# A graph network's node pass with its last products in row form, and attention layers with longer softmax blocks

## Chip, cores and metric

The kernel runs on one core of a Trainium2 chip. The metric is the time of one execution on the device in microseconds (us), as the median of several runs. All data is fp32.

## What is computed

There are 100,000 nodes of 128 channels and 50,000 edges, sorted by destination. A layer norm with relu is followed by three layers of graph attention, then a second layer norm with relu and three layers of message passing, each part added to its input:

```python
h = relu(layernorm(x))
for m in range(3):              # edges, and one self loop for every node
    t = h @ Ws[m]
    e = leaky(t[src] @ a_src + t[dst] @ a_dst, 0.2)
    alpha = softmax of e over the edges of each destination (and its self loop)
    h = h + sigmoid(segment_sum(alpha * t[src], dst) + bias[m])
x = x + h
h = relu(layernorm(x))
for m in range(3):
    e = relu(concat(h[src], h[dst], e) @ We[m] + be[m])      # no e in the first
    h = relu(concat(h, segment_sum(e * w, dst)) @ Wn[m] + bn[m])
out = x + h
```

A node without incoming edges has only itself: its attention is 1, so h = h + sigmoid(h @ Ws[m] + bias[m]), and its message sum is 0, so h = relu(h @ Wn[m][0:128] + bn[m]).

## The kernel before

The **setup** loads the constants, builds index and mask records for the edges on VectorE, and stores them. In it SyncE's instructions load and store, TensorE turns `slots` and `wcol` (L444), and VectorE splits the biases into three bf16 parts and spreads them over `brow3` and `brow7` (L399 to L420), whose products with ones add a bias to a bank.

The **node pass** treats every node as if it had no edges. It goes over 196 groups of 4 x 128 nodes, fully written out. `unrolled()` takes, per engine, a list of (lag, function): at step s the function works on group s - lag, in the order of the list. So lists and lags set the order. A group passes two chains. The d chain enters by transposes (`enter`, bank 0), then three times: `product` (channels on the partitions, banks 2 to 4, L674), a sigmoid on ScalarE with the bias as a per-partition value (`gate`, L746), an addition on VectorE (`add`, L842) and transposes back to rows (`back`, banks 5 to 7, L684), which `rows_of` copies out (L856). After the third, VectorE adds the raw rows in place of copying (L859): `mid`. The z chain normalises `mid`, enters by bank 1 and does the same with `zproduct` (L693), `relu` on ScalarE (L757), `zback` (L703) and `zrows_of` (L869, L871). Both chains share the banks 2 to 7. The lags are

```python
LAG_P, LAG_B = [7, 9, 11], [9, 11, 13]
LAG_ZP, LAG_ZB = [23, 24, 25], [24, 25, 26]
```

In every fourth step VectorE also computes the scales of a layer norm (`scales`, `newton`) for four groups at once; `stats` gathers their moments.

Nodes with edges are then done again, and their rows overwritten: an edges pass, three **attention passes** and three net passes over 98 groups of 4 x 128 edges. In an attention pass `flat()` orders the steps, again by lags. GpSimd gathers the source rows into a ring (32 groups in layer 0), VectorE forms their dots with the attention vector (L1272). Seven groups make a block of the softmax: a chain of small operations on VectorE (L1172 to L1261) with TensorE's transposes between, which gives two columns of factors. ScalarE scales the gathered rows by the first (`scale`, L1561), VectorE adds the own rows by the second (`add_self`, L1281, four of 128x128), TensorE turns them (L1511), VectorE sums over edges with a scan (L1291), and a product with the weight follows (bias at L1518, product at L1521). The last pass ends with a layer norm, `normalise`, in blocks of seven groups too.

## Time and profile before

| | us |
|---|---|
| median of 3 runs (lowest to highest) | 5987.25 (5984.44 to 5992.86) |
| the profiled execution | 5985.62 |
| its span in the profile | 5982.7 |
| TensorE, VectorE, ScalarE, GpSimd busy | 5037.3, 4340.4, 3501.0, 3454.3 |
| setup ends, node pass starts | 53.47 |
| node pass ends, edges pass starts | 1896.31 |
| attention layer 0 starts | 2116.66 |
| net passes start | 3852 |

The busy times are sums over the span of engines that work side by side. A stage starts here where SyncE issues its first load. Outside the span lie 2.92 us of the profiled execution.

### The profile page before, as it was taken

How to read it: one execution, taken by the hardware profiler on the slowest of the kernel's cores; microseconds unless marked ns; L12 is line 12 of the kernel's file. 1: busy time of each engine (PE TensorE's matmuls, PEld its weight loads, DVE VectorE, ACT ScalarE, POOL GpSimd, SP SyncE). 2: the span in 40 equal slices, each digit the busy share in tenths (PEclk: the TensorE clock that was granted, in tenths of full speed). 3: DMA queues.
4: the chain of work that ended last, by engine and by line, in shares of the span. 5: the costliest groups of instructions: out<-in, count | busy, mean ns of one | idle time of the engine just before them, and what ended most of it. 6: DMA issues, size and time to landing. Idle time of an engine off the chain costs nothing. (4 is left out here: it accounts for less than half of the span.)

```text
span 5982.7 us, 100419 instructions
## 1 busy us (share of the span) xinstructions
PE 5037.3 (84%) x23800; PEld 3011.7 (50%) x23800; DVE 4340.4 (73%) x11925; ACT 3501.0 (59%) x7689; POOL 3454.3 (58%) x3533
## 2 busy tenths in 40 slices
PE   4999999999994768847774888799989997888785
PEld 2666666666662234424442444467656664433332
DVE  7988888888874989958885899666645555544453
ACT  4888888888874956645664576644434443222221
POOL 3544444444421647437773776177766655777777
PEclk9999999999997978877887899899999999988897
DMA  9999997777654957646664798689979985444442
GB/s 220 306 301 299 301 302 243 240 247 239 229 190 161 303 164 225 202 130 175 202 199 139 232 296 290 225 274 276 276 254 289 285 264 149 132 128 131 131 129 82
DMA packets 936669, 1325.02 MB, mean 221 GB/s; under 512 B 251064, under 2 KB 400941, under 8 KB 929739
## 3 DMA queue, kind: packets, MB, share of 16 engines
q1 hardware_dynamic: 723330, 1114.91, 56.2%
q0 software_dynamic: 112896, 202.19, 14.0%
q10 hardware_dynamic: 100016, 3.20, 1.3%
q8 instruction: 149, 2.44, 0.2%
q14 instruction: 278, 2.28, 0.1%
HBM read 674.27 MB, written 654.27 MB: 222 GB/s over the span
## 5 line engine op out<-in xcount | busy, mean ns | idle before, releaser
L1753 POOL DMA_INDIRECT n_xs<-table,look x1176 | 1115.8, 949 | 608.5 <-issue 321.6
L1443 POOL DMA_INDIRECT g_xs<-table,look x784 | 779.4, 994 | 453.7 <-issue 235.3
L1899 DVE TENSOR_TENSOR_SCAN n_dT<-n_km,n_dT,bank 128x512 f32<-128x512 uint8 x291 | 372.5, 1280 | 464.2 <-PE bank L1780 458.8
L630 POOL DMA_INDIRECT p_rows<-in_x_dram,dst_ix x392 | 391.4, 998 | 487.4 <-DMA raw_rows<-p_rows 266.3
L638 POOL DMA_INDIRECT table<-slot_pair,map_ix x392 | 396.4, 1011 | 455.3 <-ACT n_sg L746 247.8
L674 PE MATMUL bank<-n_xT,gat_w 128*128 128x512 f32 (+1 forms) x1176 | 545.4, 600 | 18.5 <-ACT n_xT L738 16.2
L693 PE MATMUL bank<-n_zT,wn 128*128 128x512 f32 (+1 forms) x1176 | 538.1, 593 | 6.6 <-ACT n_zT L738 6.6
L1765 POOL DMA_INDIRECT out_dram<-n_xn,n_row_of x392 | 385.5, 983 | 141.5 <-issue 117.9
L1561 ACT ACTIVATE g_xw<-g_xs,g_cols 128x128 f32<-128x128 f32 x1176 | 370.6, 386 | 77.6 <-PE bank L1511 50.2
L1881 ACT ACTIVATE n_xn<-bank 128x512 f32<-128x512 f32 x98 | 58.4, 596 | 606.1 <-DMA out_dram<-n_xn,n_row_of 606.1
L869 DVE COPY n_ro<-bank 128x512 f32<-128x512 f32 (+1 forms) x392 | 256.4, 685 | 197.7 <-PE bank L703 134.5
L1861 ACT ACTIVATE n_eT<-bank,edge_b 128x512 f32<-128x512 f32 x294 | 201.4, 685 | 331.9 <-PE bank L1800 331.8
L1934 DVE SCALAR_TENSOR_TENSOR n_oT<-bank,n_midT 128x512 f32<-128x512 f32 x98 | 67.8, 692 | 442.9 <-PE bank L1834 442.9
L1918 DVE TENSOR_TENSOR_SCAN n_aT<-n_km,n_aT,bank 128x512 f32<-128x512 uint8 x291 | 372.5, 1280 | 22.7 <-DVE bank L1912 11.8
L1272 DVE CUSTOM_DVE_ANT_0 g_junk<-g_xs,v_src 128x128 f32<-128x128 f32 x1176 | 270.7, 280 | 156.0 <-DMA g_xs<-table,look 155.5
L842 DVE TENSOR_TENSOR n_xT<-n_xT,n_sg 128x512 f32<-128x512 f32 (+1 forms) x588 | 369.5, 683 | 9.1 <-ACT n_sg L746 4.3
L1521 PE MATMUL bank<-gat_w,g_acc 128*128 128x128 f32 x2352 | 374.9, 307 | 0.0
L757 ACT ACTIVATE n_zT<-bank,node_b 128x512 f32<-128x512 f32 (+1 forms) x588 | 359.4, 674 | 22.0 <-PE bank L693 21.5
L1291 DVE TENSOR_TENSOR_SCAN g_acc<-g_gb,g_acc,bank 128x512 f32<-128x512 f32 x291 | 366.8, 1261 | 2.6 <-PE bank L1511 2.5
L746 ACT ACTIVATE n_sg<-bank,gat_b 128x512 f32<-128x512 f32 (+1 forms) x588 | 358.3, 674 | 5.9 <-PE bank L674 5.8
L703 PEld LDWEIGHTS bank<-ident,n_zT 128*128 128x128 f32 (+1 forms) x2352 | 271.3, 142 | 162.0 <-issue 159.3
L1521 PEld LDWEIGHTS bank<-gat_w,g_acc 128*128 128x128 f32 x2352 | 314.7, 208 | 74.1 <-issue 74.1
(278 smaller groups left out, 12515.0 us busy)
## 6 DMA issues: line engine op xcount, KB each, us to landing
table<-n_ro SPq DMA_DIRECT2D x768, 256.0 KB
g_gb<-decays SPq DMA_DIRECT2D x294, 256.0 KB
n_xd<-table SPq DMA_DIRECT2D x294, 256.0 KB
table<-g_xn SPq DMA_DIRECT2D x196, 256.0 KB, 3.9
g_xo<-table SPq DMA_DIRECT2D x196, 256.0 KB
n_nb<-norm_floats SPq DMA_DIRECT2D x196, 256.0 KB
edge_feats<-n_eT SPq DMA_DIRECT2D x196, 256.0 KB
table<-n_xn SPq DMA_DIRECT2D x196, 256.0 KB
```

The source lines that it names most:

```text
L630: q.indirect_dma_start(out=edge_rows[e % UX][:, u, :], out_offset=None, in_=x, in_offset=bass.IndirectOffsetOnAxis(ap=dst_ix[:, t:t + 1], ...
L638: q.indirect_dma_start(out=table0_pairs, out_offset=bass.IndirectOffsetOnAxis(ap=map_ix[:, t:t + 1], axis=0), in_=slot_pair[:, t, :], in_o ...
L674: T.matmul(banks[2 + m][:, :, 0:p], lhsT=gat_w[:, m, :], rhs=xT[m][g][:, :, 0:p], start=True, stop=True).then_inc(d_mm[m], 1)
L693: T.matmul(banks[2 + m][:, :, 0:p], lhsT=wn[m][:, 0, :], rhs=zT[m][g][:, :, 0:p], start=True, stop=True).then_inc(c_mm[m], 1)
L842: V.tensor_tensor(xT[m + 1][g][:, :, 0:p], xT[m][g][:, :, 0:p], sg[m][g][:, :, 0:p], ALU.add).then_inc(d_ad[m], 1)
L1443: q.indirect_dma_start(out=xs[g % XR][:, u, :], out_offset=None, in_=tables[l], in_offset=bass.IndirectOffsetOnAxis(ap=src_ix[:, t:t + 1] ...
L1521: last = T.matmul(to[:, u, :], lhsT=acc[g % 3][:, u * P:(u + 1) * P], rhs=gat_w[:, l, :], start=False, stop=True, skip_group_check=True)
L1561: last = S.activation(xw[g % 3][:, u, :], xs[g % XR][:, u, 0:C], ACT.Copy, scale=column(g, 0, u))
L1753: q.indirect_dma_start(out=xs.buffers[g % UE][:, u, :], out_offset=None, in_=tables[L], in_offset=bass.IndirectOffsetOnAxis(ap=look[:, t, ...
L1765: q.indirect_dma_start(out=out, out_offset=bass.IndirectOffsetOnAxis(ap=row_of[:, t:t + 1], axis=0), in_=xn.buffers[g % UE][:, u, :], in_o ...
L1899: V.tensor_tensor_scan(in_order(dT[g][:, :]), kept(g), in_order(flat_banks[1]), 0.0 if begins(g) else carry(dT[g.before(1)]), ALU.mult, AL ...
L1918: V.tensor_tensor_scan(in_order(aT[g][:, :]), kept(g), in_order(messages_of(g)), 0.0 if begins(g) else carry(aT[g.before(1)]), ALU.mult, A ...
```

## The change

**Setup.** The identity is loaded first, TensorE turns `slots` and `wcol` before it waits for all constants, the split of the biases stands ahead of the records on VectorE, the copies into `brow3` and `brow7` are made by ScalarE, and the boundary rows of the tables, with their zero stores, are gone.

**Node pass.** The last product of both chains is made with nodes on the partitions: `row_product` puts the bias into the bank by a product of ones with `brow`, then adds four 128x128 products whose stationary operand is the chain's tile and whose moving operand is the weight. The bank then holds rows, so that the last transposes, `add(2)` and the last `relu` fall away. `gate_rows` takes the sigmoid of bank 4. `rows_of(1)` copies and adds the raw rows, `gated_rows` adds the gate to `mid`, and `out_rows_of` forms max(bank 7, 0) + mid. The last two stand at the head of VectorE's step, one lag behind the products.

**Attention passes.** Layer 0's blocks become 5, 9, five of 14, 9 and 5 groups, those of the layers 1 and 2 stay at seven; the steps of scaling and what follows come from the end of a block (`scale_at`), which is a lag of 23 for a block of 14 and 16 for one of 7. In the layers 0 and 2 ScalarE scales two of the four own rows (`so`), and VectorE does two as before and adds the other two in one 128x256 operation. The last normalisation's blocks end with 4 and 3.

```diff
-ROWS = EP + NB + N
+ROWS = EP + N
+SIZES = [[5, 9] + 5 * [14] + [9, 5], 14 * [7], 14 * [7]]
+NORM_SIZES = 13 * [7] + [4, 3]
...
-                    do(V.memset(nothing[:, :, :], 0.0))
...
-                    for l in range(LAYERS):
-                        do(V.tensor_copy(brow3[l][:, :, :], brest[:, l:l + 1, :].broadcast_to([3, U, C])))
...
                 def _(pe):
+                    pe.wait_ge(s_ey, 16)
+                    pe.wait_ge(s_el, 16 * len(edge_loads))
+                    for of, k in ((slots, 2), (wcol, 3)):
+                        for u in range(U):
+                            last = T.transpose(banks[k][0:GE, u, :], of[:, u:NT:U], ident[:, :])
+                        last.then_inc(s_tr, 1)
                     pe.wait_ge(s_cl, 16 * len(consts))
...
+                    a.wait_ge(s_dv, mark["bias"])
+                    for l in range(LAYERS):
+                        S.activation(brow3[l][:, :, :], brest[:, l:l + 1, :].broadcast_to([3, U, C]), ACT.Copy)
...
-                    sp.wait_ge(s_dv, mark["unused"])
-                    for l in range(1, 2 * LAYERS):
-                        sp.dma_start(tables[l][EP:NODE0, :].rearrange("(j p) c -> p j c", p=BP), nothing[:, :, :])\
...
+                    def row_product(bank, of, bias, weight, ready, freed, made):
+                        def fn(g):
+                            p = parts(g)
+                            pe.wait_ge(ready, g.count())
+                            after(pe, freed, g)
+                            T.matmul(bank[0:p, :, :], lhsT=ones3[:, 0:p], rhs=bias, start=True, stop=False,
+                                     skip_group_check=True)
+                            for k in range(U):
+                                last = T.matmul(bank[0:p, k, :], lhsT=of[g][:, k, 0:p], rhs=weight, start=False, stop=True,
+                                                skip_group_check=True)
+                            last.then_inc(made, 1)
+                        return fn
...
-                    unrolled(pe, GT, [(LAG_P[m], product(m)) for m in range(3)]
-                             + [(LAG_B[m], back(m)) for m in range(3)]
+                    unrolled(pe, GT, [(LAG_P[m], product(m)) for m in range(2)]
+                             + [(LAG_P[2], row_product(banks[4], xT[2], brow3[2][:, :, :], gat_w[:, 2, :],
+                                                       d_ad[1], d_sg[2], d_mm[2]))]
+                             + [(LAG_B[m], back(m)) for m in range(2)]
                              + [(6, enter(banks[0], h, done1, d_c0, d_t0))]
-                             + [(LAG_ZP[m], zproduct(m)) for m in range(3)]
-                             + [(LAG_ZB[m], zback(m)) for m in range(3)]
+                             + [(LAG_ZP[m], zproduct(m)) for m in range(2)]
+                             + [(LAG_ZP[2], row_product(banks[7], zT[2], brow7[2][0:3, :, :], wn[2][:, 0, :],
+                                                        c_re[1], c_rw[2], c_mm[2]))]
+                             + [(LAG_ZB[m], zback(m)) for m in range(2)]
                              + [(22, enter(banks[1], zr, done2, c_c0, c_t0))], UN)
...
+                    def gate_rows(g):
+                        p = parts(g)
+                        a.wait_ge(d_mm[2], g.count())
+                        after(a, d_rw[2], g, 2)
+                        S.activation(sg[2][g][0:p, :, :], banks[4][0:p, :, :], ACT.Sigmoid).then_inc(d_sg[2], 1)
...
+                            copied = V.tensor_copy(ro[m][g][0:p, :, :], banks[5 + m][0:p, :, :])
+                            if m == 1:
                                 after(v, done2, g, UN)
+                                copied = V.tensor_tensor(group_of(of_macro(mid, g), g), banks[5 + m][0:p, :, :],
+                                                         group_of(of_macro(xm, g), g), ALU.add)
+                            copied.then_inc(d_rw[m], 1)
...
+                    unrolled(v, GT, [(LAG_P[m] + 1, add(m)) for m in range(2)]
+                             + [(LAG_P[2] + 1, gated_rows), (LAG_ZB[2], out_rows_of)]
                              + [(1, newton), (0, stats(0, xm, x_ld))]
-                             + [(LAG_B[0], rows_of(0)), (1, newton), (LAG_B[1], rows_of(1)), (LAG_B[2], rows_of(2))]
+                             + [(LAG_B[0], rows_of(0)), (1, newton), (LAG_B[1], rows_of(1))]
...
+            scale_at = step_behind(lambda g: ends[block_of[g]] + 10)
...
+            UA = 0 if l == 1 else 2
...
+                            for u in range(U - UA, U):
+                                last = S.activation(so[g % 2][:, u - U + UA, :], xo[g % OR][:, u, :], ACT.Copy,
+                                                    scale=column(g, 1, u))
...
-                            for u in range(U):
+                            for u in range(U - UA):
...
+                            if UA:
+                                last = V.tensor_tensor(xw[g % 3][:, U - UA:U, :], xw[g % 3][:, U - UA:U, :], so[g % 2][:, :, :],
+                                                       ALU.add)
```

The order of TensorE's instructions in one step of the node pass, before: the last product and the transposes of the d chain (`n_xT`; its first two products stand ahead), an entry, then the z chain (`n_zT`).

```order
L674 MATMUL bank<-n_xT_2,gat_w 128x512
L684 MATMUL bank<-ident,n_xT_0 128x128 x4
L684 MATMUL bank<-ident,n_xT_2 128x128 x4
L684 MATMUL bank<-ident,n_xT_0 128x128 x4
L665 MATMUL bank<-ident,n_h 128x128 x4
L693 MATMUL bank<-n_zT_0,wn 128x512
L693 MATMUL bank<-n_zT_1,wn 128x512
L693 MATMUL bank<-n_zT_0,wn 128x512
L703 MATMUL bank<-ident,n_zT_1 128x128 x4
L703 MATMUL bank<-ident,n_zT_0 128x128 x4
L703 MATMUL bank<-ident,n_zT_1 128x128 x4
L665 MATMUL bank<-ident,n_zr 128x128 x4
```

The same step of the changed kernel, from the d chain's two products to the second set of z transposes; `brow_2` and `ones` are the bias product.

```order
L682 MATMUL bank<-n_xT_1,gat_w 128x512 x2
L691 MATMUL bank<-brow_2,ones 128x512
L694 MATMUL bank<-gat_w,n_xT_3 128x128 x4
L705 MATMUL bank<-ident,n_xT_1 128x128 x4
L705 MATMUL bank<-ident,n_xT_3 128x128 x4
L673 MATMUL bank<-ident,n_h 128x128 x4
L714 MATMUL bank<-n_zT_1,wn 128x512
L714 MATMUL bank<-n_zT_0,wn 128x512
L691 MATMUL bank<-brow_2,ones 128x512
L694 MATMUL bank<-wn,n_zT_1 128x128 x4
L724 MATMUL bank<-ident,n_zT_0 128x128 x4
L724 MATMUL bank<-ident,n_zT_1 128x128 x4
```

The third product and the third set of transposes of each chain are gone, and a bias product with four small products stands behind the two large products, ahead of the transposes.

The order on VectorE in a step that has the Newton steps of a layer norm (`n_sc`), before: from the second of the three additions (L842) to the last row operation.

```order
L842 TENSOR_TENSOR n_xT_2<-n_xT_2,n_sg_0 128x512
L842 TENSOR_TENSOR n_xT_0<-n_xT_0,n_sg_0 128x512
L823 TENSOR_TENSOR n_sc<-n_sc 128x32
L825 SCALAR_TENSOR_TENSOR n_sc<-n_sc 128x32
L827 SCALAR_TENSOR_TENSOR n_sc<-n_sc 128x32
L788 BN_STATS n_st<-n_xm 128x6 x4
L856 COPY n_ro_1<-bank 128x512
L823 TENSOR_TENSOR n_sc<-n_sc 128x32
L825 SCALAR_TENSOR_TENSOR n_sc<-n_sc 128x32
L827 SCALAR_TENSOR_TENSOR n_sc<-n_sc 128x32
L856 COPY n_ro_1<-bank 128x512
L859 TENSOR_TENSOR n_mid<-bank,n_xm 128x512
```

The same of the changed kernel, behind its two additions (now L872).

```order
L897 TENSOR_TENSOR n_mid<-n_mid,n_sg_0 128x512
L911 SCALAR_TENSOR_TENSOR n_ro_0<-bank,n_mid 128x512
L853 TENSOR_TENSOR n_sc<-n_sc 128x32
L855 SCALAR_TENSOR_TENSOR n_sc<-n_sc 128x32
L857 SCALAR_TENSOR_TENSOR n_sc<-n_sc 128x32
L818 BN_STATS n_st<-n_xm 128x6 x4
L885 COPY n_ro_1<-bank 128x512
L853 TENSOR_TENSOR n_sc<-n_sc 128x32
L855 SCALAR_TENSOR_TENSOR n_sc<-n_sc 128x32
L857 SCALAR_TENSOR_TENSOR n_sc<-n_sc 128x32
L885 COPY n_ro_1<-bank 128x512
L888 TENSOR_TENSOR n_mid<-bank,n_xm 128x512
```

With the two additions, four large operations and not three stand ahead of the Newton steps; the addition to `mid` is now fed by the second row copy's bank.

The order on ScalarE in one step of attention layer 0, before, from the scaling of the gathered rows to the copy of the dots.

```order
L1561 ACTIVATE g_xw<-g_xs,g_cols 128x128 x4
L1567 ACTIVATE g_xh<-g_xo 128x512
L1579 ACTIVATE g_th<-bank 128x512
L1594 ACTIVATE g_nT<-bank 128x512
L1599 ACTIVATE g_dt<-bank 2x512
```

And of the changed kernel.

```order
L1652 ACTIVATE g_xw<-g_xs,g_cols 128x128 x4
L1657 ACTIVATE g_so<-g_xo,g_cols 128x128 x2
L1664 ACTIVATE g_xh<-g_xo 128x512
L1676 ACTIVATE g_th<-bank 128x512
L1692 ACTIVATE g_nT<-bank 128x512
L1697 ACTIVATE g_dt<-bank 2x512
```

Two scalings of own rows (`g_so`) stand behind the four of gathered rows.

## Rows read from the trace of the kernel before

**Rows 1.** Busy time of each engine in three stretches (node pass, attention layer 0, layer 2)
```profile
200.00:1600.00 1400.00, 1397.31 (x7039) 907.04 (x7038) 1247.82 (x3440) 1231.63 (x2561) 643.86 (x646) 1.00 0.84 272
2202.00:2480.00 278.00, 233.95 (x1187) 130.07 (x1185) 273.80 (x1055) 199.33 (x482) 212.03 (x217) 0.91 0.78 225
3316.00:3700.00 384.00, 336.10 (x1409) 186.66 (x1410) 365.98 (x1564) 253.73 (x672) 292.02 (x302) 0.98 0.90 285
```

**Rows 2.** Order of time of TensorE, one node-pass step: start, length, engine, line, operation
```profile
1002.80 2.74 PE L693 MATMUL bank<-n_zT,wn 128*128 128x512 f32 x6
1005.38 1.47 PE L703 MATMUL bank<-ident,n_zT 128*128 128x128 f32 x12
...
1007.13 2.74 PE L674 MATMUL bank<-n_xT,gat_w 128*128 128x512 f32 x6
...
1014.03 1.87 PE L703 MATMUL bank<-ident,n_zT 128*128 128x128 f32 x12
...
1016.17 1.02 PE L674 MATMUL bank<-n_xT,gat_w 128*128 128x512 f32 x2
```

**Rows 3.** Order of time of TensorE in attention layer 2
```profile
3700.66 0.60 PE L1511 MATMUL bank<-ident,g_xw 128*128 128x128 f32 x4
3701.19 0.39 PE L1518 MATMUL bank<-brow,ones 3*128 3x512 bf16 x1
3701.50 1.16 PE L1521 MATMUL bank<-gat_w,g_acc 128*128 128x128 f32 x8
3702.50 1.02 PE L1531 MATMUL bank<-g_xo,ident 128*128 128x512 f32 x2
```

**Rows 4.** Order of time of TensorE in the last net pass
```profile
5102.61 1.02 PE L1834 MATMUL bank<-n_aT,wn 128*128 128x512 f32 x2
5103.56 0.38 PE L1804 MATMUL bank<-n_n,ones 3*128 3x512 bf16 x1
```

**Rows 5.** Order of time of VectorE in the same node-pass step
```profile
1006.02 1.29 DVE L869 COPY n_ro<-bank 128x512 f32<-128x512 f32 x2 [1.61 <-issue]
...
1009.35 1.90 DVE L842 TENSOR_TENSOR n_xT<-n_xT,n_sg 128x512 f32<-128x512 f32 x3
...
1014.49 0.68 DVE L859 TENSOR_TENSOR n_mid<-bank,n_xm 128x512 f32<-128x512 f32 x1
```

**Rows 6.** Order of time of the setup; in brackets idle time before and its releaser
```profile
13.71 29.91 SPq L474 DMA_DIRECT2D table<-nothing  x5
...
21.88 0.69 DVE L337 COPY slot_row<-bank 98x512 f32<-98x512 f32 x1 [9.64 <-PE bank L444]
...
41.13 0.54 DVE L399 CAST bpart<-bias_rows 3x768 bf16<-3x768 f32 x1
...
47.55 0.41 DVE L416 CAST brow<-brest 3x512 bf16<-3x512 f32 x1
...
51.54 0.54 DVE L423 COPY v_src<-bank 128x384 f32<-128x384 f32 x1
...
53.47 1.50 SPq L598 DMA_DIRECT2D n_xm<-in_x_dram  x3
```

**Rows 7.** Groups of VectorE's instructions, attention layer 0, 2202 to 2480
```profile
L1291 DVE TENSOR_TENSOR_SCAN g_acc<-g_gb,g_acc,bank 128x512 f32<-128x512 f32 x59 | 74.4, 1260 | 0.1
```

**Rows 8.** Order of time of VectorE near the end of layer 0
```profile
2545.31 1.14 DVE L1281 SCALAR_TENSOR_TENSOR g_xw<-g_xo,g_cols,g_xw 128x128 f32<-128x128 f32 x4 [0.34 <-ACT g_xw L1561]
...
2549.06 1.13 DVE L1281 SCALAR_TENSOR_TENSOR g_xw<-g_xo,g_cols,g_xw 128x128 f32<-128x128 f32 x4
2550.12 1.27 DVE L1291 TENSOR_TENSOR_SCAN g_acc<-g_gb,g_acc,bank 128x512 f32<-128x512 f32 x1
```

**Rows 9.** Order of time of GpSimd at the end of layer 0's gathers
```profile
2486.99 1.06 POOL L1443 DMA_INDIRECT g_xs<-table,src_ix  x1 [0.30 <-issue]
```

**Rows 10.** Order of time of ScalarE at the end of layer 0
```profile
2571.20 1.26 ACT L1561 ACTIVATE g_xw<-g_xs,g_cols 128x128 f32<-128x128 f32 x4
```

**Rows 11.** The groups of VectorE's instructions in attention layer 2, 3316 to 3700
```profile
L1291 DVE TENSOR_TENSOR_SCAN g_acc<-g_gb,g_acc,bank 128x512 f32<-128x512 f32 x71 | 89.4, 1259 | 0.0
```

More of the change, by code:

```diff
@@ L19 @@
 BP = NB // BJ
[L20 to L21 removed]
+ROWS = EP + N
+NODE0 = EP
 GN = N // (P * U)
@@ L887, in flat @@
         def flat(groups, work):
-            for s in range(groups + max(lag for lag, _ in work)):
-                for lag, fn in work:
-                    if 0 <= s - lag < groups:
-                        fn(s - lag)
+            work = [([g + lag for g in range(groups)] if isinstance(lag, int) else lag, fn) for lag, fn in work]
+            for s in range(1 + max(steps[-1] for steps, _ in work)):
+                for steps, fn in work:
+                    for g in range(groups):
+                        if steps[g] == s:
+                            fn(g)
         def ready(eng, sem, n):
@@ L1058, in gat_pass, with step_behind, later @@
             last_layer = l == LAYERS - 1
-            ends = [(S_ + 1) * SG - 1 for S_ in range(GE // SG)]
-            XR, OR = FIRST if l == 0 else 20, 9
+            sizes = SIZES[l]
+            NBL = len(sizes)
+            block_of = [k for k, n in enumerate(sizes) for _ in range(n)]
+            begins = [sum(sizes[:k]) for k in range(NBL + 1)]
+            ends = [b - 1 for b in begins[1:]]
+            SB = max(sizes)
+            norm_of = [k for k, n in enumerate(NORM_SIZES) for _ in range(n)]
+            norm_begins = [sum(NORM_SIZES[:k]) for k in range(len(NORM_SIZES) + 1)]
+            norm_ends = [b - 1 for b in norm_begins[1:]]
+            def step_behind(ready_at):
+                steps = []
+                for g in range(GE):
+                    steps.append(max(ready_at(g), steps[-1] + 1 if steps else 0))
+                return steps
+            scale_at = step_behind(lambda g: ends[block_of[g]] + 10)
+            def later(n):
+                return [s + n for s in scale_at]
+            normal_at = step_behind(lambda g: scale_at[norm_ends[norm_of[g]]] + 9)
+            XR, OR = FIRST if l == 0 else SB + 13, 9
             G0 = len(rows_before)
```

325 lines of the change are left out of this document (176 added, 149 removed).

## The prediction

> **What bounds the kernel now.** I read the share of busy time by stretch first, then the order of time of the engine that is full in each stretch. [rows 1] has three stretches. In the first, 1,400 us of the node pass, the reader is to see TensorE busy 1397.31 of 1,400 us at a granted clock of 1.00, with VectorE at 1247.82 and ScalarE at 1231.63: the pass is bound by TensorE, and what TensorE issues per step is its time. In the second (layer 0 of the graph attention) VectorE is busy 273.80 of 278 us and ScalarE 199.33; in the third (layer 2) VectorE 365.98 of 384, with DMA at 0.90. Layer 1, the edges pass and the three net passes get no work added or taken on the engine that they wait for (layer 1 keeps its blocks of seven and all its operations), so I price them at nothing.
>
> TensorE's step in the node pass is in [rows 2]: from 1002.80 to 1005.38 three 128x512 products, 2.58 us or 0.86 each; to 1007.13 four times four transposes (three sets back to rows, one entry of the other chain), 1.75 or 0.437 each. Two such chains are 2 x 4.33 = 8.66 us. The step from 1007.13 to 1016.17 takes 9.04, because its twelve transposes at 1014.03 take 1.87 and not 1.47: a stall of 0.40 that comes in every fourth step, when VectorE also makes the layer norm's scales.
>
> **Node pass, the products.** Removed per chain: one product and four transposes, 0.86 + 0.437 = 1.297 us. Added: a bias product of 512 bf16 columns over three rows, and four 128x128 fp32 products. The same forms run at the same full clock in layer 2 [rows 3]: four transposes at 3700.66 hand over to the bias product at 3701.19, 0.53 later where four transposes alone cost 0.437, so about 0.095 us is lost in front of the bias product; this takes 0.31 (to 3701.50), and the four products 1.00 (to 3702.50). In front of a bias product that follows a 128x512 product the loss is the same: 5102.61 to 5103.56 is 0.95 and not 0.86 [rows 4]. In the changed order both row products stand behind a 128x512 product. So one costs 0.095 + 0.31 + 1.00 = 1.41, which is 0.11 more than it replaces; two in each step add 0.226, and the step grows from 8.65 to 8.875. With 196 groups and a last lag of 26, 170 steps hold both chains: 170 x 0.226 = +38. The steps at both ends, with one chain, add about 25 x 0.11 = +3.
>
> The Trainium skill, "TensorE: Matmul & The Clock Gate", section "Step-by-step: what each phase is for", says that TensorE pulls the next weight load ahead of a running product, so that the load is hidden. By that rule the row product would take no more than its columns, and the change would gain; here [rows 3] and [rows 4] show 0.095 us lost at each turn to the bias product, so the trace agrees only in part, and I keep the rows (what the rule would give is rival C).
>
> VectorE has as many 128x512 operations per step as before, and ScalarE one fewer; at 1247.82 of 1,400 us VectorE doesn't become the bound. One new wait is TensorE's: the z row product overwrites bank 7, which VectorE's fourth operation of the same step has to read for the group before. Behind that wait would stand two sets of transposes and the entry, for which VectorE and ScalarE wait. With the times worked out below it is read by 2.06 + 4 x 0.60 = +4.46 of the step, and overwritten at 1.72 + 1.41 + 0.87 + 0.44 + 1.72 = +6.16: 1.7 us of slack, so nothing.
>
> **Node pass, the stall.** In the long step VectorE starts its additions at 1009.35, 2.22 us after TensorE's step began, and its last row operation at 1014.49, 5.14 later [rows 5]. Before it stand three row operations and the scales, from 1006.02 (0.64 us after the first transposes of the z chain) to 1009.35; with 0.60 us between large operations, 1.53 of it is the scales. After the change two copies stand there, so VectorE starts at -1.31 (two sets of four transposes and an entry before the step) + 0.64 + 1.20 + 1.53 = +2.06. But four large operations, not three, come before the Newton steps, and it is now the addition, not the copy, that frees bank 6: it ends at 2.06 + 5.14 + 0.60 + 0.68 = +8.48. TensorE wants bank 6 for the second set of z transposes at 1.72 + 1.41 + 0.87 + 0.44 + 1.72 + 1.41 + 0.44 = +8.0. Stall about 0.56 with the semaphore, 0.16 more than now, in 43 steps: +7. Bounds: the stall vanishes, -17; 0.85 us, +19. Node pass: 38 + 3 + 7 = **+48** (from +24 to +60).
>
> **Setup.** VectorE waits 9.64 us in front of its copy at 21.88 for transposes that TensorE starts only after all constants, though their inputs come first; that wait goes. The copies from 47.55 to 51.54, 3.99 us, go to ScalarE, which is empty there. SyncE's row at 13.71 (29.91 us for five stores) goes [rows 6]. VectorE alone would end 13.6 us earlier. But the bias splitting, from 41.13 to 47.55, now stands in front of the index records, so these come only 9.64 - 6.42 = 3.2 us earlier, at about 38; the last stores are issued behind them and have to land before the stage can close at what is 53.47 now. I take **-11**, bounds -9 (stores landing late) and -13.6 (VectorE alone).
>
> **Layer 0 of the attention.** VectorE passes 59 groups in 278 us, 4.71 each [rows 7]; a step without the chain of small softmax operations takes 3.75, 2545.31 to 2549.06 [rows 8]. So a chain costs 0.96 x 7 = 6.7 us per block of seven, and nine blocks for fourteen save 33. Four own-row operations take 1.06 (2549.06 to 2550.12); two, and one addition of twice the width, I price at 0.53 + 0.33, between one 128x128 at 0.27 and a 128x512 at 0.60: -0.20 x 98 = -19. VectorE's sum falls by 52, to some 4.1 us per group. Three things stand in the way. GpSimd's gathers take 278 / 217 = 1.28 each, 5.12 per group [rows 1], and already run without a gap to 2486.99 [rows 9]; the ring of 32 groups that they fill is freed later by the larger second and third blocks, which I estimate at one step net, 4 us. So the last dots, now just ahead of 2549.06, come to 2496 or so (2487 + 5 for the last group + 4) and no lower: VectorE's 52 can just be had. ScalarE's 199.33 over 59 groups is 3.38 per group; half of its four scalings at 1.26 [rows 10] makes it 4.0. And the lag from dots to sums grows by seven steps, which at the end run empty at 4.0 each: +28, and +8 for the fourteen that were there. Sum -52 + 28 + 8 = -16: **-16**, bounds -5 (the gathers come still later) and -35 (the chains' saving with no longer end).
>
> **Layer 2.** 71 groups in 384 us are 5.41 each [rows 11], VectorE 95% busy; GpSimd needs 4 x 292.02 / 302 = 3.9 busy, and 1.27 x 4 = 5.1 with its gaps. The own-row saving of 0.20 on 98 groups is -20 at most; with DMA at 0.90 I take **-12**, bounds -4 and -20. ScalarE now waits for a load of own rows one step sooner than VectorE did, with its tanh and joins queued behind; that load is issued a step sooner too, relative to the scaling, so I price it at nothing. The split last normalisation lets ScalarE begin three groups sooner, at most 3.8 us of scalings by [rows 10]: -2.
>
> **Sum.** 48 - 11 - 16 - 12 - 2 = +7. The profiled execution took 5985.62 us, 1.63 less than the median of the runs, so the median goes to about **5994**. A measurement of this kernel tells some 0.2%, 12 us, from no change.
>
> **Rivals.**
> A, slower: the attention layers give little, because gathers (layer 0) and DMA (layer 2) hold them: -5 and -4, and the stall is 0.85 in place of 0.56 (+60). 60 - 11 - 5 - 4 - 1 = +39, 6026; halfway it is +20, 6007. For it: GpSimd without gaps and DMA at 0.90. Against: VectorE's 98% in the second stretch. It decides where both layers give under 20 us together. 0.32.
> B, faster: the stall goes, as it would if VectorE starts 0.5 us earlier in the long step, and the layers give -28 and -18: 24 - 11 - 28 - 18 - 2 = -35, 5952. For it: ScalarE's lost operation. Against: four large operations ahead of the Newton steps. 0.21.
> C, faster, by hidden weight loads: a row product takes 0.31 + 4 x 0.22 = 1.20 us, the four products of [rows 3] without the slow first one. Then a chain gains 0.10 and the node pass 170 x 0.19 = 33: -33 - 11 - 16 - 12 - 2 = -74, about 5913. The rule of the Trainium skill's TensorE page that is told above would give this. Against it stand both losses of 0.095. 0.04.
> D: the change does not act, since what TensorE loses in the node pass is what the other stages give: the forecast, within 12 us, 5975 to 5999 as its own range. 0.43.
>
> **How the numbers follow.** A is slower, B and C faster, D the same: 0.25 faster, 0.43 same, 0.32 slower. The range from 5962 to 6022 takes in most of B and A and leaves out C and the far thirds of both, about 0.2.
>
> **What would show it.** TensorE's step in the node pass at 8.87 us, with a longer one every fourth time; 0.95 from the last 128x512 product to the bias product, 0.31 for this, 1.00 for the four. The node pass starting near 42 us. In layer 0, the last sum some 16 us earlier measured from the layer's first gather, a VectorE share below 0.9, and idle time of VectorE put down to gathers. Layer 2's groups at 5.3 us. It is wrong if the step stays at 8.65 or under, if the long step's stall has gone, or if a layer slows because a row of the own nodes, wanted one step sooner on ScalarE, lands too late.

## The result, and the profile after

The changed kernel takes 6023.52 us (median of 4 runs, 6019.44 to 6027.75) against 5987.7 for the kernel before: a ratio of 1.006, 95% interval 1.0044 to 1.0076. It is slower by 36 us, outside the range by 1.5 us, and the forecast of "no change" was wrong. The stages, from the first load of each to that of the next in the two profiled executions:

| stage | before | changed | difference | forecast |
|---|---|---|---|---|
| setup | 53.5 | 47.4 | -6.1 | -11 |
| node pass | 1842.8 | 1907.2 | +64.4 | +48 |
| edges pass | 220.4 | 218.9 | -1.5 | 0 |
| attention layer 0 | 500.6 | 496.3 | -4.3 | -16 |
| attention layer 1 | 599.4 | 597.9 | -1.5 | 0 |
| attention layer 2 | 635.8 | 621.3 | -14.5 | -14 |
| net passes | 2130.2 | 2131.5 | +1.3 | 0 |
| span | 5982.7 | 6020.4 | +37.7 | +7 |

Three stages miss by about 5 us or more. In the runs below whose code for a stage is the changed kernel's, the edges pass varies by 2 us, the nets by some 4, the node pass from 1904.6 to 1909.4, layer 0 from 496 to 508 and layer 1 from 590 to 603; so layer 0's -4.3 of the changed kernel is no firm gain at all.

The busy times of the changed kernel in three stretches, to be held against [rows 1]. The columns are the stretch and its length, the busy time of TensorE, of its weight loads, of VectorE, ScalarE and GpSimd (with the number of instructions), the granted clock as a share of 2.4 GHz, the share of the DMA engines and GB/s:

```profile
200.00:1600.00 1400.00, 1381.97 (x7751) 920.31 (x7750) 1214.01 (x3335) 1091.54 (x2325) 612.19 (x625) 1.00 0.83 265
2257.00:2535.00 278.00, 232.21 (x1179) 130.53 (x1178) 253.65 (x989) 229.10 (x601) 215.68 (x205) 0.92 0.79 224
3367.00:3751.00 384.00, 345.38 (x1462) 192.99 (x1462) 365.38 (x1546) 304.27 (x840) 294.25 (x295) 0.99 0.89 289
```

In the node pass TensorE is still the full engine at full clock, and ScalarE has lost 140 us of work without any use. In layer 0 VectorE fell from 98% to 91%, and GpSimd issued 205 gathers where it issued 217 in the same 278 us, though it was busy for longer: 1.05 us each, not 0.98. That no row of before had shown.

The order of time of TensorE in the changed node pass, a step with scales and the start of a plain one:

```profile
1027.13 1.88 PE L682 MATMUL bank<-n_xT,gat_w 128*128 128x512 f32 x4
1028.94 0.39 PE L691 MATMUL bank<-brow,ones 3*128 3x512 bf16 x1
1029.26 1.16 PE L694 MATMUL bank<-gat_w,n_xT 128*128 128x128 f32 x8
1030.25 1.04 PE L705 MATMUL bank<-ident,n_xT 128*128 128x128 f32 x8
...
1034.69 0.60 PE L724 MATMUL bank<-ident,n_zT 128*128 128x128 f32 x4
1035.71 0.63 PE L724 MATMUL bank<-ident,n_zT 128*128 128x128 f32 x4 [0.42 <-issue]
...
1036.61 1.88 PE L682 MATMUL bank<-n_xT,gat_w 128*128 128x512 f32 x4
...
1045.48 1.88 PE L682 MATMUL bank<-n_xT,gat_w 128*128 128x512 f32 x4
```

It answers to [rows 2], and its pieces to [rows 3] and [rows 4]. Two products take 1.81 (1027.13 to 1028.94: 1.72 and the loss of 0.09), the bias product 0.32, the four products 0.99. The plain step is 8.87 us (1036.61 to 1045.48), the long one 9.48: the stall of 0.61 stands between the two sets of z transposes. The profile names no releaser for it; VectorE's row says that bank 6 is read until 1035.60, just ahead of TensorE's start at 1035.71:

```profile
1034.92 0.68 DVE L888 TENSOR_TENSOR n_mid<-bank,n_xm 128x512 f32<-128x512 f32 x1
```

Forecast were 8.875 and 0.56. From the 14th to the 157th entry of the z chain the two kernels take 1251.9 and 1291.2 us, +39.3 for 143 steps; by the forecast 143 x (0.226 + 0.16 / 4) = +38. So this part was right, and the 16 us of the miss are elsewhere: from the 157th to the 170th entry 118.9 us became 126.6, from there to the 196th 191.5 became 212.7, and behind the last entry 63.0 became 56.2.

What waits there is in the view of waits of the changed kernel from 1755 to 1954, TensorE's and VectorE's (us in total, times, the longest):

```profile
PE bank L691 <- DVE n_ro L911: 33.1, 9, 8.6
```
```profile
DVE n_ro L911 <- DMA out_dram<-n_ro: 54.7, 17, 7.7
```

TensorE's bias product into bank 7 waits for VectorE's last sum (L911), which waits for the store of the output rows of two groups earlier. From 300 to 1600 us neither wait has a row. The kernel before has waits at its end too (from 1700 to 1896 TensorE waits 24.4 us for VectorE's z rows, and those wait for stores), so the sum of the waits alone doesn't give the difference. The other part is in the busy time. The 26 last entries, before and changed (columns as above):

```profile
1641.80:1833.30 191.50, 176.46 (x872) 114.76 (x871) 135.55 (x368) 144.64 (x293) 44.01 (x45) 0.97 0.55 189
1685.70:1898.30 212.60, 188.79 (x986) 126.10 (x985) 136.92 (x368) 127.17 (x267) 42.93 (x44) 0.93 0.51 170
```

TensorE stands still for 24 us, not 15, and its granted clock is 0.93 on the mean, a mixture of its two levels, 2.4 and 1.2 GHz, where it was 0.97. In the trace every stretch at the lower level begins during such a wait or just behind one (the wait from 1816.1 to 1821.2, the lower level from 1820.7 to 1830.9).

The setup of the changed kernel, in order of time (issues of SyncE):

```profile
13.64 0.37 SPq L481 DMA_DIRECT2D node_slots<-map_rows  x1
...
39.20 1.61 SPq L494 DMA_DIRECT2D last_marks<-last_mark  x1
...
47.35 0.81 SPq L606 DMA_DIRECT2D n_xm<-in_x_dram  x2
```

Last stores are issued at 39 as forecast, but the stage closes at 47.35, where 42.3 was forecast.

### The profile page after: what moved, and what is told of

The parts are those of the page before. It is cut to its first block and busy times, and to the rows that moved or that the text cites. A ratio compares the mean times of both kernels' runs of the same rounds, so it can differ in the third digit from the quotient of the medians.

```text
span 6020.4 us, 101966 instructions
## 1 busy us (share of the span) xinstructions
PE 5062.1 (84%) x24936; PEld 3054.3 (51%) x24936; DVE 4281.3 (71%) x11624; ACT 3478.5 (58%) x7898; POOL 3468.7 (58%) x3533
## 5 line engine op out<-in xcount | busy, mean ns | idle before, releaser
L1980 ACT ACTIVATE n_xn<-bank 128x512 f32<-128x512 f32 x98 | 58.5, 596 | 624.0 <-DMA out_dram<-n_xn,n_row_of 614.6
L682 PE MATMUL bank<-n_xT,gat_w 128*128 128x512 f32 (+1 forms) x784 | 374.9, 601 | 17.4 <-ACT n_xT L763 15.6
L714 PE MATMUL bank<-n_zT,wn 128*128 128x512 f32 (+1 forms) x784 | 373.2, 598 | 8.0 <-ACT n_zT L763 8.0
L1531 POOL DMA_INDIRECT g_xs<-table,src_ix x264 | 276.5, 1047 | 143.6 <-issue 77.8
L753 ACT ACTIVATE n_h<-n_xm,n_sc 128x128 f32<-128x128 f32 (+1 forms) x784 | 320.7, 482 | 29.8 <-DVE n_sc L864 24.2
L1914 PE MATMUL bank<-wn,n_dT 128*128 128x128 f32 x1568 | 323.1, 288 | 0.0
L753 ACT ACTIVATE n_zr<-n_mid,n_sc 128x128 f32<-128x128 f32 (+1 forms) x784 | 320.5, 482 | 0.0
```

Source lines behind the costliest of these rows:

```text
L682: T.matmul(banks[2 + m][:, :, 0:p], lhsT=gat_w[:, m, :], rhs=xT[m][g][:, :, 0:p], start=True, stop=True).then_inc(d_mm[m], 1)
L714: T.matmul(banks[2 + m][:, :, 0:p], lhsT=wn[m][:, 0, :], rhs=zT[m][g][:, :, 0:p], start=True, stop=True).then_inc(c_mm[m], 1)
L753: last = S.activation(to[g][0:p, k, :], of[:, k, :], ACT.Relu, bias=t[0:p, 3, k_, r:r + 1], scale=t[0:p, 2, k_, r:r + 1])
L1531: q.indirect_dma_start(out=xs[g % XR][:, u, :], out_offset=None, in_=tables[l], in_offset=bass.IndirectOffsetOnAxis(ap=src_ix[:, t:t + 1] ...
```

## The experiments

A turn is here the change of TensorE from fp32 products to a bf16 one, or back. Runs 2 to 8, 10 and 11 were timed once, so that their stage times are to be held against the spread of the same code given above.

Theory: every part does what its rows say, and the kernel is slower because of the node pass alone; its causes are the turns around the bias products, bank 6 in the long step, and the output store at the end. Rival: the stages hang together, or other costs (weight loads of the small products, a VectorE that is full) are behind the same numbers.

**1. The old node pass.** The changed kernel with the third products, transposes, gate and relu of before, and VectorE's old order.

```diff
-                    unrolled(pe, GT, [(LAG_P[m], product(m)) for m in range(2)]
-                             + [(LAG_P[2], row_product(banks[4], ...
+                    unrolled(pe, GT, [(LAG_P[m], product(m)) for m in range(3)]
+                             + [(LAG_B[m], back(m)) for m in range(3)]
```

> The changed kernel with the node pass of before (products and transposes of the third stage, the gate and the last relu in column form, VectorE's old order); setup and attention passes stay changed. Theory (the node pass alone makes the kernel slower, all other stages are faster or equal): the node pass takes 1843 us as in the kernel before, 64 less than the changed kernel's 1907, and the kernel 5960 us, 0.995 of before. Rival (the stages lean on each other: setup and attention give time only because the node pass leaves its stores or gathers in another state): the node pass stays above 1860 us, or the stages behind it lose what they won, and the kernel comes out at 5985 or more.

5957.13 us, ratio 0.9953 (0.9936 to 0.9971). The node pass takes 1842.1 us, setup 47.5, layer 2 again 621.3. The theory holds: the other parts make the kernel faster by 27 us, the node pass costs 65.

**2. No bias products.**

```diff
-                            T.matmul(bank[0:p, :, :], lhsT=ones3[:, 0:p], rhs=bias, start=True, stop=False,
-                                     skip_group_check=True)
...
```

> The changed kernel without the bias product of both row products (the biases of the third attention layer and of the third net layer are left out of the nodes' rows). Theory (the bias product costs its columns and a loss on either side of it): TensorE's step of the node pass falls from 8.87 by 2 x 0.5 to 7.85 us, or to what VectorE then sets, about 7.9 on the mean over four steps. Rival (the loss lies in the four 128x128 products, each with a weight load of its own, and the bias product costs only 0.31): 8.87 - 2 x 0.31 = 8.25 us, on all steps without scales.

Plain steps of 7.84 us (7.85 expected). TensorE's order of time in a step:

```profile
1009.89 1.88 PE L682 MATMUL bank<-n_xT,gat_w 128*128 128x512 f32 x4
1011.61 1.05 PE L692 MATMUL bank<-gat_w,n_xT 128*128 128x128 f32 x8
1012.50 1.04 PE L703 MATMUL bank<-ident,n_xT 128*128 128x128 f32 x8
```

Products 1.72, and the four small ones 0.89 with nothing lost before or after: a new weight load for each costs nothing visible. All 0.5 us per row product belong to the bias product: 0.21 for its columns (0.31 less the loss behind it) and 0.3 for the turns. The long step stayed at 9.5 to 10.1, with a gap of 1.24 in the one read, between the two sets of z transposes, in the place of the stall, so that the mean step is 8.3 us and not the 7.9 expected; the node pass took 1790.4.

**3. Both bias products side by side.**

```diff
...
+                             + [(LAG_ZP[2], row_bias(banks[7], brow7[2][0:3, :, :], c_rw[2])),
+                                (LAG_P[2] - 1, row_bias(banks[4], brow3[2][:, :, :], d_sg[2])),
+                                (LAG_ZP[2], row_product(banks[7], zT[2], wn[2][:, 0, :], c_re[1], c_mm[2]))]
```

> The changed kernel with both bias products side by side: the bias of the next group's gate product goes into bank 4 right behind the bias of the z row product. The work is the same. Theory (a loss of about 0.1 us at every turn between a 512-column bf16 bias product and its fp32 neighbours): one turn in and one out fall away in each step, so the step is 8.57 to 8.67 us and the node pass 34 to 50 us shorter than the changed kernel's. Rival (0.41 us belong to each bias product wherever it stands): 8.87 us, no change.

Plain steps of 8.57 us, and the work is the same. The pair in TensorE's order of time:

```profile
1005.93 0.60 PE L689 MATMUL bank<-brow,ones 3*128 3x512 bf16 x2
1006.47 1.16 PE L698 MATMUL bank<-wn,n_zT 128*128 128x128 f32 x8
1007.46 1.04 PE L728 MATMUL bank<-ident,n_zT 128*128 128x128 f32 x8
```

Two take 0.54, not 2 x 0.31, and the four fp32 products of the d chain, now without a bias product ahead of them, fall to 0.89 (1010.49 to 1011.38 in the same trace): the loss is one of turns, 0.30 us for each turn in and out together. The node pass took 1867.6, 40 less than the changed kernel's; the long step stayed at 9.5.

**4. The gate's addition later.**

```diff
-                             + [(LAG_P[2] + 1, gated_rows), (LAG_ZB[2], out_rows_of)]
+                             + [(LAG_ZB[2], out_rows_of)]
...
-                             + [(LAG_B[0], rows_of(0)), (1, newton), (LAG_B[1], rows_of(1))]
+                             + [(LAG_B[0], rows_of(0)), (1, newton), (LAG_B[1], rows_of(1)), (LAG_P[2] + 1, gated_rows)]
```

> The changed kernel with the gate's addition to the sum rows moved from the head of VectorE's step to the place behind the second row copy and its addition. Theory (the stall of 0.61 us in every fourth step is TensorE waiting for bank 6, which VectorE frees 0.6 us too late because four large operations stand ahead): the bank is free at +7.9 us of the step, TensorE wants it at +8.0, the fourth step falls from 9.48 to 8.9 or 8.95, and the node pass by 43 x 0.55 = 24 us. Rival (VectorE's whole step with the scales is too long, whatever its order): the stall stays at 0.5 us or more, in the same place or in front of the next one.

Nearly every step is 8.87 or 8.88 us, long ones too; the node pass takes 1879.8, 27 less. The stall was one of order on VectorE.

**5. Four output buffers.**

```diff
-            ro = [ring(f"n_ro{m}_", 2) for m in range(5)]
+            ro = [ring(f"n_ro{m}_", 2 if m < 4 else 4) for m in range(5)]
...
```

> The changed kernel with four buffers (and four counters) for the output rows of the node pass where there were two. Theory (near the end of the node pass, where stores are slow, VectorE waits at the head of its step for the store of two groups earlier, and with it TensorE for bank 7): the 26 last entries of the z chain, 212.7 us from the 170th to the 196th in the changed kernel and 191.5 in the kernel before, take 195 to 203, the node pass 10 to 17 us less than 1907; the steps before keep 8.87 and 9.48. Rival (the stores as a whole set the pace of the end, whichever buffer waits): the 26 entries come earlier, but the time from the last of them to the end of the pass (56 us) grows by as much, and the node pass stays within 4 us of 1907.

The 26 last entries take 195.6 us and the node pass 1890.4, 17 less, with the steps up to the 157th entry unchanged (the 13 from there to the 170th take 121.4, not 126.6). The time behind the last entry rose from 56.2 to 62.3, so a part of the gain is given back, as the rival has it, but the pass keeps 17. VectorE's wait for the output stores has no row left over this end, and TensorE's behind it fell from 33.1 to:

```profile
PE bank L691 <- DVE n_ro L912: 13.6, 4, 7.3
```

The 26 last entries in the columns used above:

```profile
1679.10:1874.70 195.60, 181.05 (x986) 119.85 (x985) 135.41 (x367) 126.99 (x267) 43.83 (x45) 0.96 0.56 186
```

Of the 17.0 us that they lose against the changed kernel, 9.3 are waits (23.8 became 14.5), and 7.7 are TensorE's same 986 instructions, which take 181.05 us at a mean granted clock of 0.96 where they took 188.79 at 0.93. A wait was paid twice there.

**6. Blocks of seven in layer 0.**

```diff
-SIZES = [[5, 9] + 5 * [14] + [9, 5], 14 * [7], 14 * [7]]
+SIZES = [14 * [7], 14 * [7], 14 * [7]]
```

> The changed kernel with fourteen blocks of seven groups in attention layer 0, as before; half of the own rows stay on ScalarE. Theory (the large blocks give VectorE 33 us, but take them back by a hole in the gathers, slower gathers and a longer lag at the end): the layer takes 482 to 490 us, against 500.6 before and 496 with large blocks; the dots end about 412 us after the layer's start, the last sum at 468. Rival (what holds the changed layer is ScalarE with its two more scalings per group): no better than 496.

501.3 us: no gain. The rival's time came, but not for its reason, since GpSimd waited for ScalarE for less time than in the changed kernel (58.5 us, not 65.1). The gathers lasted 1.18 us each, and the last of them began 425 us after the layer's start (370 in the kernel before, 395 in the changed one). GpSimd's groups over layer 0 (x count, busy us, mean ns, then the idle time before), of the changed kernel, of this run, and of runs 8 and 11 below:

```profile
L1531 POOL DMA_INDIRECT g_xs<-table,src_ix x264 | 276.5, 1047 | 143.6 <-issue 77.8 <-ACT g_so L1657 65.1 <-DVE look L1352 0.6
```
```profile
L1531 POOL DMA_INDIRECT g_xs<-table,src_ix x264 | 311.6, 1180 | 138.0 <-issue 79.1 <-ACT g_so L1657 58.5 <-DVE look L1352 0.3
```
```profile
L1531 POOL DMA_INDIRECT g_xs<-table,src_ix x264 | 268.4, 1017 | 143.3 <-issue 75.1 <-ACT g_xw L1652 65.5 <-DVE look L1352 2.7
```
```profile
L1535 POOL DMA_INDIRECT g_xs<-table,src_ix x264 | 271.9, 1030 | 138.0 <-issue 76.9 <-ACT g_so L1661 58.3 <-DVE look L1353 2.7
```

Why they are longer is in the order of time of GpSimd and of VectorE in run 6:

```profile
2297.77 1.75 POOL L1531 DMA_INDIRECT g_xs<-table,src_ix  x1 [0.30 <-issue]
2299.82 1.20 POOL L1531 DMA_INDIRECT g_xs<-table,src_ix  x1 [0.30 <-issue]
...
2304.88 1.47 POOL L1531 DMA_INDIRECT g_xs<-table,src_ix  x1 [0.30 <-issue]
```
```profile
2297.76 0.65 DVE L1386 SCALAR_TENSOR_TENSOR g_xn<-g_th,g_xh 128x512 f32<-128x512 f32 x1
...
2298.42 0.27 DVE L1355 CUSTOM_DVE_ANT_0 g_junk<-g_xs,v_src 128x128 f32<-128x128 f32 x1
...
2299.79 0.41 DVE L1368 TENSOR_TENSOR g_xw<-g_xw,g_so 128x256 f32<-128x256 f32 x1
...
2304.87 0.65 DVE L1386 SCALAR_TENSOR_TENSOR g_xn<-g_th,g_xh 128x512 f32<-128x512 f32 x1
```

A gather takes 0.94 us when nothing is in its way. By these rows it counts what VectorE runs as the gather begins. The one at 2299.82 begins with the 128x256 addition (L1368) and ends at 2301.02, 0.82 behind it. The one at 2304.88 begins with the 128x512 operation L1386 and ends at 2306.35, 0.83 behind it; no dot is near, the next comes at 2306.79. The one at 2297.77 begins with L1386 too, the first of the four dots follows without a gap, and it ends 0.83 behind that dot.

The expectations of runs 10 and 11 put it otherwise, that a gather which *ends* among the dots has to wait for them. The traces don't bear this out: in the changed kernel 55 of layer 0's 264 gathers would end, after 0.94 us, between the start and the end of four dots, and 54 of them do end there. But of the 106 that took longer than 0.98 us, 100 end 0.78 to 0.86 behind a VectorE operation with both inputs in SBUF that ran as they began. 29 begin with L1386 (1.41 us on the mean; in the kernel before 9 begin with its like, L1300, and take 1.24) and 31 with L1368 (1.16), which the kernel before doesn't have. Against 0.94 this is some 18 us more than before, all of the 17.5 by which the gathers are longer. It is no full rule: 39 that began where one own-row operation (L1364) ends or the next one starts took 0.945, though these have two such inputs as well. Why those pass stays open.

VectorE's step without a chain is 3.56 here, exactly two lengthened gathers with their gaps (1.75 + 0.30 + 1.20 + 0.30), so the meeting repeats. In the kernel before the step is 3.75 [rows 8], three gathers of 0.94 + 0.31, which begin at the same places of every step, mostly away from L1300.

**7. The slots on ScalarE's queue.**

```diff
+                    a.wait_ge(s_dv, mark["map"])
+                    a.dma_start(node_slots.rearrange("(p n) w -> p n w", p=MAPP), map_rows[:, :, :]).then_inc(s_st, 16)
...
-                    sp.wait_ge(s_dv, mark["map"])
-                    sp.dma_start(node_slots.rearrange("(p n) w -> p n w", p=MAPP), map_rows[:, :, :]).then_inc(s_st, 16)
```

> The changed kernel with the store of the node slots (3.2 MB) issued from ScalarE's queue, not SyncE's. Theory (the setup ends 6 us after the last store was issued, not 1 to 2, because the small stores stand behind the large one in SyncE's queue): the node pass starts at 42 to 44 us, not 47.4. Rival (the large store itself lands no sooner than 46, in whichever queue): it starts at 46 to 48.

Neither: the node pass starts at 62.4. In the order of time (issues), and the stretches 30 to 35 and 45 to 50 (columns as above):

```profile
9.88 0.54 ACTq L460 DMA_DIRECT2D node_slots<-map_rows  x1
...
22.46 12.29 SPq L481 DMA_DIRECT2D wn<-in_Wn_dram  x1
...
62.36 0.81 SPq L606 DMA_DIRECT2D n_xm<-in_x_dram  x2
```
```profile
30.00:35.00 5.00, 0.00 (x0) 0.00 (x0) 0.00 (x0) 0.00 (x0) 0.00 (x0) 1.00 0.31 120
45.00:50.00 5.00, 0.92 (x4) 0.62 (x4) 4.83 (x7) 0.00 (x0) 0.00 (x0) 1.00 0.00 0
```

The edit was a bad one: the store went out 4 us sooner and ahead of the last weights, SyncE's issue of these hung for 12.29 us, and everything that needs the constants came late. A queue of its own does not keep the large store out of the way of the others. What it does show is a DMA share of 0.31 at 30 to 35, when little but this store can move. The store is 125 packets of 25.6 KB, 1.01 us each on the mean; in the changed kernel they run from 14.9 to 41.2 us, so 125 x 1.01 / 26.3 = 4.8 of the 16 engines at a time, and the last packets of the small stores end at 45.9. In the kernel before they run from 14.6 to 41.3, and the stage ends 12 us later. Run 7 shows one thing more: its last store is issued at 59.41, when little else moves, and its last packet ends at 61.08, 1.7 us later. The same store of the changed kernel, issued at 39.20 with the large one still moving, needs 6.7.

**8. Own rows on VectorE in layer 0, large blocks kept.**

```diff
-            UA = 0 if l == 1 else 2
+            UA = 0 if l < 2 else 2
```

> The changed kernel with all own rows of attention layer 0 on VectorE, as before; its large blocks stay. Theory (with large blocks the layer's middle is paced by gathers and its end by the lag, so that VectorE's 0.2 us per group count in the first half only): the layer takes 496 to 508 us, within 12 us of the changed kernel's, with the end shorter by 8 (ScalarE's step 3.4 in place of 3.7) and the first fifty groups longer by 10. Rival (VectorE still sets the pace): 19 us more, 515.

486.2 us, 10 less than the changed kernel's and better than both expected; runs 9 and 12, with the same layer, take 481.4 and 478.2, and no run of the seven with the changed kernel's layer comes below 496. With VectorE's step at 3.75 again the gathers last 1.017, and the last begins at 387. ScalarE has two scalings fewer per group here, so it is a rival; but of the 10 us nearly 9 are gained ahead of the last dots, which follow the gathers, and GpSimd's wait for ScalarE stayed (65.5 us, 65.1 before). Doing less on VectorE had made the layer slower. The spread of the same layer fits: where the last gather begins 394 to 397 us after the start, the layer takes 496 to 500, and where it begins at 402 and 405 (runs 4 and 3), 503 and 508.

**9. Four edits together** (3, 4, 5 and 8).

> The changed kernel with four edits: both bias products side by side, the gate's addition behind the second row copy, four output buffers in the node pass, and all own rows of attention layer 0 on VectorE. Theory (the four causes are separate and their gains add): TensorE's step of the node pass is 8.57 us in every step, the pass takes 1815 to 1830 us (before 1843, changed 1907), layer 0 486, layer 2 621, the kernel 5925 to 5935 us, 0.990 of before. Rival (with TensorE's step at 8.57 VectorE's four steps with the scales become the bound and the stall comes back): one step in four stays at 9 us or more, the node pass at 1840 or more, the kernel at 5945 or more.

5923.02 us, ratio 0.9895 (0.9878 to 0.9911); node pass 1828.8, layer 0 481.4, layer 2 619.3. The gains add (94 us singly in their two stages, 93 together); the rival has a point, since one step in four is 8.88 and not 8.57.

**10 and 11. Blocks of seven with a memset per group**, of 128x128 and of 128x320.

```diff
...
                             last.then_inc(selfed, 1)
+                            if l == 0:
+                                v.wait_ge(filled, g)
+                                V.memset(spare[:, :], 0.0).then_inc(filled, 1)
```

> The changed kernel with blocks of seven groups in attention layer 0 (half of the own rows on ScalarE, as in the run with blocks of seven), and one more VectorE instruction per group there, a 128x128 memset of a tile that nobody reads, about 0.17 us. VectorE's step without a softmax chain was 3.75 us in the kernel before, three gathers of 1.25, and 3.55 in the run with blocks of seven, where the gathers lasted 1.18 on the mean and not 0.98. Theory (a gather that ends while VectorE takes its dots has to wait for them; at 3.75 three gathers fit one step and miss the dots, at 3.55 they drift into them): with the step back near 3.75 the gathers fall to 1.05 or less and end at 395 or sooner (425 in the run without the memset), and the layer takes 490 to 500 us although VectorE has more to do. Rival (the wider addition itself, or ScalarE's scaled own rows, slow the gathers): they stay at 1.15 or more and the layer at 501 or more.

> As the run with blocks of seven and a memset per group, but the memset is 128x320, about 0.3 us. The 128x128 one cost only 0.08 us of VectorE's step (3.59 with it), the gathers fell from 1.18 to 1.075 on the mean and the layer from 501.3 to 491.7 us. Theory (gathers that end while VectorE takes its dots wait for them; at a step of 3.75 three gathers of 1.25 fit and miss them): the step without a chain comes to 3.70 to 3.75, the gathers to 1.03 or less, and end at 390 or sooner. Rival (the fall was chance, of the phase in which this one run fell): the gathers are back at 1.10 or more.

Run 10: the step is 3.59, the gathers last 1.075 and the last begins at 396.5, the layer takes 491.7 (501.3 without the memset). The theory's 1.05 isn't reached; the step is far from 3.75. Run 11: the step is 3.79, the gathers last 1.03 and the last begins at 384.7. The layer itself takes 508.7 there, with the last dots 52 us behind the last gather, since VectorE now has more to do. More VectorE work made gathers shorter twice, with ScalarE's work unchanged. So their length follows from where they fall against VectorE's step; that it is L1386 and L1368 that hold them is read from the rows of run 6 and the changed kernel, and no run tests it by itself.

**12. The four edits, and the first norm's moments later.**

```diff
-                             + [(1, newton), (0, stats(0, xm, x_ld))]
+                             + [(1, newton)]
...
+                                (0, stats(0, xm, x_ld))]
```

> The kernel with all four edits, and in it the moments of the first layer norm taken behind the gate's addition, not ahead of the row copies. Theory (the 0.31 us that are left in every fourth step of the node pass are still TensorE waiting for bank 6: the bank is free at 2.06 + 5.14 + 0.68 = +7.88, TensorE wants it at +7.70; the moments, 0.79 us, need not stand ahead of it): the fourth step falls to 8.57 as well, the node pass by 43 x 0.3 = 13 us to about 1816, the kernel to 5908 to 5914. Rival (VectorE's four steps are full, and a stall comes at another place): the fourth step keeps 0.2 us or more and the node pass 1825.

5906.5 us, ratio 0.9869 (0.9852 to 0.9885): 78 us less than the kernel before, measured beside it, and 117 less than the changed kernel. The node pass takes 1816.4, and every step 8.57, the long ones too:

```profile
1004.50 1.88 PE L682 MATMUL bank<-n_xT,gat_w 128*128 128x512 f32 x4
...
1013.07 1.45 PE L682 MATMUL bank<-n_xT,gat_w 128*128 128x512 f32 x3
```

## Why the prediction was wrong, by its own steps

**Node pass, the products:** right. Step 8.87 for 8.875, with each piece as costed; runs 2 and 3 show that the pieces are what they were taken for, but that about 0.1 of the bias product's 0.31 belongs to the turn, which leaves the sum as it is. The Trainium skill's "TensorE: Matmul & The Clock Gate", section "Step-by-step: what each phase is for", has weight loads pulled ahead of running products; run 2 agrees for fp32 behind fp32 (0.89 us for four), while the turns to and from the bias product stay outside what it says, with 0.30 us in run 3.

**Node pass, the stall:** right in place and cause (run 4), 0.61 for 0.56.

**Node pass, the end:** the step that failed most. "The steps at both ends ... add about 25 x 0.11 = +3" counted TensorE's work only, and the wait for bank 7 was priced "1.7 us of slack, so nothing" from a step in the middle of the pass, where stores land in time. At the end VectorE's last sum stands at the head of its step and waits 54.7 us for output stores, TensorE 33.1 behind it. Run 5 puts 17 us on it, which is the +16 that were missing. The prediction had no term for the clock either: of these 17 us some 8 are TensorE's own instructions at a granted clock of 0.93 in place of 0.96, the lower level following its waits.

**Setup:** -6.1 for -11. That VectorE is done at 39 was right, and "the last stores ... have to land" was the right mechanism with the wrong size: they landed at 45.9, not 41, behind a 26 us store that the kernel before hides. Run 7 makes the large store the likely cause, since the last store lands in 1.7 us there, when the large one is through, and in 6.7 beside it; it moved the loads as well, so it doesn't show it alone.

**Layer 0:** -4.3 for -16. The lag at the end cost 27 us (77 from the last dots to the last sum, 50 before) where +36 was forecast. The step that failed is that the last dots "come to 2496 or so", 379 us after the layer's start: they came at 401.5. For the gathers, on which they wait, ended 25 us later than before, measured from the layer's start, not 4: 17.5 by longer gathers (276.5 - 259.0 us busy) and 7.6 by the ring (idle on ScalarE 65.1 against 57.5). The price of a gather was taken from the old kernel as if it didn't depend on what VectorE does beside it.

**Layer 2:** right, -14.5 for -14; a group takes 384 / 73 = 5.26 us (5.3 forecast). 98 groups at 0.15 less give all of it, so that the 2 us of the split last normalisation aren't seen apart.

Rival A gave the sign and nearly the size (+39), but by luck: the stall was not 0.85, layer 2 gave its share, and it has no term for the end of the node pass.

## What to carry to other kernels

Price a moved wait in the stretch where the thing that it waits for is slowest, not only in the steady part: an operation that waits for a store cost more at the head of VectorE's step than further back, and two more buffers took its wait away. Read the granted clock in such a stretch too, since a wait of TensorE can lower it and then costs more than itself. A small product of another type between fp32 products costs its turns more than its columns, so put such products side by side. Where GpSimd issues gathers beside VectorE's work, their periods count: saving 0.2 us on VectorE cost more in gathers than it gave, and the length of a gather has to be read again after every change of VectorE's step.

## What the runs showed of the hardware that was not expected

An indirect gather's issue on GpSimd lengthens from 0.94 to 1.20 us when it begins with a 128x256 VectorE addition of two SBUF tiles, and to 1.47 when it begins with a 128x512 operation on two, ending 0.82 us behind either. The Trainium skill, "SBUF — State Buffer", section "Who interferes with whom", says that a VectorE instruction with two SBUF inputs contends with a GpSimd instruction that reads SBUF; the rows of run 6 agree for these two, while 39 gathers of the changed kernel that began between two own-row operations, with two SBUF inputs as well, took 0.945.

A store of 3.2 MB from 125 rows took 26 us with 0.31 of the DMA engines busy (30 to 35 us in run 7), and beside it an issue of a weight load on the other queue took 12.29 us. The Trainium skill, "DMA: Bandwidth & Descriptors", section "Why a DMA increments its semaphore by 16 and not by 1", says that a transfer from SyncE's or ScalarE's queue uses the largest number of engines up to 16 that divides its outer dimensions; for 125 rows that is 5, 0.31 of 16, and the trace of run 7 agrees.

Two bf16 bias products of 512 columns in a row take 0.54 us, one alone 0.31 to 0.32 and about 0.2 more around it, and four 128x128 fp32 products 0.89 behind an fp32 product and 0.99 behind a bias product.

A 128x128 memset (0.17 us long in its row) lengthened VectorE's step by only 0.03 us, from 3.56 to 3.59.
